# Ids, biases and gate weights in long rows turned on TensorE, and late inputs loaded behind the first stored batch

**Profile.** One profiled execution on the slowest core, in us unless ns is written; L12 is line 12 of the kernel. 1 busy time (PEld: TensorE's weight loads), 2 busy tenths in 40 slices (PEclk: granted clock), 3 DMA queues, 4 the chain that ended last, 5 costly groups with the idle time before them and its releaser, 6 DMA issues.

```text
span 308.5 us, 6743 instructions
## 1 busy us (share of the span) xinstructions
PE 257.5 (83%) x1913; PEld 229.7 (74%) x1913; DVE 113.7 (37%) x418; ACT 112.9 (37%) x416; POOL 147.8 (48%) x228
## 2 busy tenths in 40 slices
PE   7899972106799999999999999999999999458870
PEld 6677750004689899999999999988999999457750
DVE  7548888799511211101101111111101212103696
ACT  4354573200042342442342343342442342306860
POOL 5775521656495555454464554554464454510000
PEclk9999996555789999999999999999999999955995
DMA  4411220307892951765326136482177112268022
GB/s 77 77 28 38 71 68 1 104 0 194 216 261 64 274 138 48 213 189 154 113 84 168 51 94 162 123 251 73 56 199 213 48 46 58 47 142 297 26 78 102
DMA packets 44647, 35.81 MB, mean 116 GB/s; under 512 B 20178, under 2 KB 40420, under 8 KB 44628
## 3 DMA queue, kind: packets, MB, share of 16 engines
q1 hardware_dynamic: 40132, 25.46, 29.8%
q0 software_dynamic: 4496, 10.13, 11.9%
HBM read 28.06 MB, written 7.50 MB: 115 GB/s over the span
## 4 chain that ended last, share of the span: by engine, by line
PE 63%; DVE 16%; POOL 6%; issue 5%; ACT 4%; DMA 4%; POOLq 0%; DVEq 0%; SPq 0%; ACTq 0%
PE pY L1214 24%; PE pA L1198 15%; PE pA L1203 10%; DVE ys L896 3%; POOL h L510 2%; POOL xg L502 2%; DMA ys<-y_rows 2%; PE pA L1144 2%; DVE ys L997 2%; PE pY L1128 2%; DMA xg<-x_rows,token_i 2%; DVE ys L1002 1%; PE pY L1129 1%; PE pX L1188 1%; PE pX L1189 1%
## 5 line engine op out<-in xcount | busy, mean ns | idle before, releaser
L648 ACT ACTIVATE hT<-pA,b_s 128x128 f32<-128x128 f32 x234 | 64.6, 375 | 129.6 <-PE pA L1203 129.6
L1214 PE MATMUL pY<-W_s,hT 128*128 128x192 f32 x468 | 86.4, 335 | 0.0
L1214 PEld LDWEIGHTS pY<-W_s,hT 128*128 128x128 f32 x468 | 75.0, 190 | 4.6
L961 DVE COPY yo<-pY 128x192 f32<-128x192 f32 x39 | 14.0, 358 | 145.3 <-PE pY L1214 145.3
L522 POOL DMA_INDIRECT y_rows<-yo,dest_i x39 | 39.2, 1004 | 52.3 <-DVE yo L961 48.8
L1198 PE MATMUL pA<-xs,W_m 128*128 128x128 f32 x468 | 60.1, 280 | 1.1 <-DVE xs L951 1.1
L502 POOL DMA_INDIRECT xg<-x_rows,token_i x44 | 43.6, 992 | 35.1 <-POOL token_i L499 35.1
L1198 PEld LDWEIGHTS pA<-xs,W_m 128*128 128x128 f32 x468 | 56.4, 195 | 1.8 <-DVE xs L951 0.8
L1203 PE MATMUL pA<-xs,W_r 64*128 64x128 f32 x468 | 37.1, 292 | 0.0
L1203 PEld LDWEIGHTS pA<-xs,W_r 64*128 64x128 f32 x468 | 29.6, 190 | 4.8 <-issue 0.2
L456 POOL TENSOR_SCALAR x<-h,mu,rs 128x192 f32<-128x192 f32 x16 | 16.6, 1046 | 18.5 <-DVEq L855 10.3
(11 more groups left out here) (248 smaller groups left out, 302.8 us busy)
## 6 DMA issues: line engine op xcount, KB each, us to landing
W_s<-in_L_ffn_W_dram SPq DMA_DIRECT2D x15, 576.0 KB, 5.6
W_m<-in_L_ffn_W_dram SPq DMA_DIRECT2D x15, 384.0 KB, 3.3
ys<-y_rows SPq DMA_DIRECT2D x8, 384.0 KB, 7.7
W_r<-in_L_ffn_W_dram SPq DMA_DIRECT2D x30, 96.0 KB, 3.5
x_rows<-x SPq DMA_DIRECT2D x8, 192.0 KB, 2.0
out_dram<-ys SPq DMA_DIRECT2D x8, 192.0 KB, 1.9
xg<-x_rows,token_i POOLq DMA_INDIRECT x44
y_rows<-yo,dest_i POOLq DMA_INDIRECT x39, 2.4
```

Source lines behind the costliest of these rows:

```text
L648: ins = nc.scalar.activation(hT[v][:, j * P:(j + 1) * P], units(v, j), ACT.Gelu, bias=b1_s[u][:, j:j + 1])
L1214: mm = pe.matmul(pY[v][:, 0:D], hT[v][:, j * P:(j + 1) * P], W2_s[u][:, j, :], start=(j == 0), stop=(j == HC - 1))
```

**Timings so far.**

| what | value |
|---|---|
| measured time, median of 3 runs | 313.02 us (310.24 to 313.28) |
| profiled execution, its own time | 311.14 us |
| span of that execution | 308.5 us |
| PE busy in the span | 257.5 us (83%) |
| DVE busy | 113.7 us (37%) |
| ACT busy | 112.9 us (37%) |
| POOL busy | 147.8 us (48%) |

**Task.**

```python
h = embed_table[x] @ proj_up.T                          # x: 8 x 256 ids, table 12565 x 64, proj_up 192 x 64
n = layernorm(h)
q, k, v = n @ Wq.T + bq, n @ Wk.T + bk, n @ Wv.T + bv
h = h + ((q @ k.T) / sqrt(192)) @ v                     # linear: no softmax
n = layernorm(h)
pg, pe = softmax(n @ Wg + bg), softmax(n @ We + be)     # 4 groups, 4 experts in each
out = sum over the top 2 groups of pg * (top expert's pe * (gelu(n @ W1 + b1) @ W2 + b2))
y = out @ Wp + bp
return h + layernorm(y) * gamma + beta
```

**Patch.** The ids are loaded as 8 rows of 256, cast to float, turned on TensorE in two transposes and cast back to int32. The three biases are loaded as rows and turned into the columns that the products need. Wg and We are loaded as five rows of 768 values and turned in eight transposes, behind which TensorE waits for ScalarE's copy of them. The projection is loaded into a contiguous buffer and written twice by one copy. VectorE makes the identity earlier and clears lT, gv and bb behind the ids. The loads of gate_b, b2, Wp, bp, gamma and beta are issued behind the store of the first batch of x2. Below, declarations are left out.

```diff
@@ -242,6 +246,9 @@
         ps_b = pY[0][0:R1, 0:DL]
         ps_o = pY[1][:, 0:CB * DL].rearrange("p (c d) -> p c d", c=CB)
 
+        ps_ids = pA[0][:, 0:NT].rearrange("p (c b) -> p c b", c=CB)
+        ps_bias = pA[0][0:D // 2, 16:22].rearrange("p (a m) -> p a m", a=2)
+        ps_rows = pA[0][0:D // 2, 64:64 + 8 * C].rearrange("p (a e c) -> p a e c", a=2, e=4)
         ps_pr = pA[1][:, 0:D]
         ps_mean = pA[1][0:D // 2, 512:512 + RANK]
         ps_w = [ps[0:D // 2, 0:2 * D].rearrange("p (b n) -> p b n", b=2) for ps in (pX[0], pY[0], pY[1])]
...
@@ -339,19 +347,19 @@
         @block.sync
         def _(sp):
             with nc.allow_non_contiguous_dma(reason="small weights and ids"):
-                sp.dma_start(ids[:, :].rearrange("p (b c) -> p b c", c=CB),
-                             x.rearrange("b (p c) -> p b c", c=CB)).then_inc(ids_in, 16)
-                sp.dma_start(proj_s[:, :, 0, :], proj.rearrange("(p a) r -> p a r", a=2)).then_inc(proj_in, 16)
-                for n, (w, b) in enumerate(((Wv, bv), (Wk, bk), (Wq, bq))):
-                    sp.dma_start(vkq[:, n, :, 0:D], w.rearrange("(p a) d -> p a d", a=2)).then_inc(vkq_in, 16)
+                sp.dma_start(ids_row[:, :], x).then_inc(ids_in, 16)
+                sp.dma_start(proj_raw[:, :, :], proj.rearrange("(p a) r -> p a r", a=2)).then_inc(proj_in, 16)
                 for n, b in enumerate((bv, bk, bq)):
-                    sp.dma_start(vkq[:, n, :, D:D1], b.rearrange("(p a o) -> p a o", a=2, o=1)).then_inc(vkq_in, 16)
+                    sp.dma_start(bias_row[n:n + 1, :], b.rearrange("(o d) -> o d", o=1)).then_inc(bias_in, 16)
+                for n, w in enumerate((Wv, Wk, Wq)):
+                    sp.dma_start(vkq[:, n, :, :], w.rearrange("(p a) d -> p a d", a=2)).then_inc(vkq_in, 16)
+                sp.dma_start(gate_row[0:1, :], Wg.rearrange("(o d) e -> o (d e)", o=1)).then_inc(gate_in, 16)
+                sp.dma_start(gate_row[1:C, :], We.rearrange("g d e -> g (d e)")).then_inc(gate_in, 16)
                 sp.wait_ge(zeros, 1)
                 sp.dma_start(M2[RANK:R1, 0:D], bv.rearrange("(a d) -> a d", a=1)).then_inc(vkq_in, 16)
-                we = We.rearrange("g d e -> d g e")
-                sp.dma_start(gates[:, :, 0, :], Wg.rearrange("(p a) e -> p a e", a=2)).then_inc(gate_in, 16)
-                for a in range(2):
-                    sp.dma_start(gates[:, a, 1:C, :], we.rearrange("(p a) g e -> a p g e", a=2)[a]).then_inc(gate_in, 16)
+
+            def later_loads():
+
                 sp.dma_start(gate_b[:, 0, :], bg.partition_broadcast(P)).then_inc(gate_b_in, 16)
                 sp.dma_start(gate_b[:, 1:C, :], be.partition_broadcast(P)).then_inc(gate_b_in, 16)
                 sp.dma_start(b2_s[:, :], b2.rearrange("g e d -> (g e) d")).then_inc(b2_in, 16)
@@ -366,6 +374,8 @@
                 rows = slice(CB * b, CB * b + CB)
                 sp.dma_start(x_store[:, rows, 0:D], x2[:, rows, :]).then_inc(x2_out, 16)
                 sp.dma_start(x_store[:, rows, D:ROW], x2[:, rows, P:D]).then_inc(x2_out, 16)
+                if b == 0:
+                    later_loads()
 
 
             sp.wait_ge(b2p_ev, 1)
@@ -438,7 +448,7 @@
             iota = dict(allow_small_or_imprecise_dtypes=True)
             pool.iota(diff[:, :], [[1, P]], base=0, channel_multiplier=-1, **iota).then_inc(consts, 1)
             pool.iota(step_i[:, 0:1], [[0, 1]], base=0, channel_multiplier=1).then_inc(consts, 1)
-            pool.wait_ge(ids_in, 16)
+            pool.wait_ge(ids_ready, 1)
             for i in range(NT):
                 pool.indirect_dma_start(emb[:, i, :], None, table, bass.IndirectOffsetOnAxis(
                     ap=ids[:, i:i + 1].bitcast(U32), axis=0)).then_inc(gathered[i // CB], 16)
@@ -581,6 +591,8 @@
                     for m in range(3):
                         act.wait_ge(vkqT_mm, m + 1)
                         copy(vkqT[:, m, :, :], ps_w[m], vkqT_ev)
+                    act.wait_ge(rows_mm, 1)
+                    copy(gates[:, :, :, :].rearrange("p a c e -> p a e c"), ps_rows, rows_kept)
                 if stage(s, 2):
                     b = s - 2
                     act.wait_ge(gram_mm, b + 1)
@@ -699,7 +711,17 @@
                 dve.wait_ge(dve_done, made[0])
 
             nc.vector.memset(warm[:, :], 1.0).then_inc(warm_set, 1)
-            for buffer in (PcT, PT, M1T, M2, lT, gram, gv, bb):
+            dve.wait_ge(consts, 1)
+            nc.vector.tensor_scalar(ident[:, :], diff[:, :], 0.0, None, ALU.is_equal).then_inc(masks, 1)
+            for buffer in (PcT, PT):
+                nc.vector.memset(buffer[:], 0.0)
+            dve.wait_ge(ids_in, 16)
+            nc.vector.tensor_copy(ids_f[:, :], ids_row[:, :]).then_inc(ids_cast, 1)
+            for buffer in (M1T, M2, gram):
+                nc.vector.memset(buffer[:], 0.0)
+            dve.wait_ge(ids_mm, 1)
+            nc.vector.tensor_copy(ids[:, :].rearrange("p (b c) -> p c b", c=CB), ps_ids).then_inc(ids_ready, 1)
+            for buffer in (lT, gv, bb):
                 ins = nc.vector.memset(buffer[:], 0.0)
             ins.then_inc(zeros, 1)
             nc.vector.memset(ones[:, :], 1.0)
@@ -710,10 +732,9 @@
             nc.vector.memset(mean_w[:, :], 1.0 / D)
             link(nc.vector.memset(lh[:, :, :, RANK:R1], 1.0))
             nc.vector.memset(carry[:, :, 0:1], 0.0)
-            dve.wait_ge(consts, 1)
-            nc.vector.tensor_scalar(ident[:, :], diff[:, :], 0.0, None, ALU.is_equal).then_inc(masks, 1)
             dve.wait_ge(proj_in, 16)
-            nc.vector.tensor_copy(proj_s[:, :, 1, :], proj_s[:, :, 0, :]).then_inc(proj_twice, 1)
+            nc.vector.tensor_copy(proj_s[:, :, :, :], proj_raw[:, :, :].unsqueeze(2).to_broadcast([D // 2, 2, 2, RANK])).then_inc(
+                proj_twice, 1)
             nc.vector.tensor_scalar(before[:, :], diff[:, :], 0.0, -1.0, ALU.is_gt, ALU.add).then_inc(masks, 1)
 
             dve.wait_ge(consts, 2)
@@ -734,8 +755,8 @@
             dve.wait_ge(mean_mm, 1)
             nc.vector.tensor_tensor(Pc[:, :, :], proj_s[:, :, 0, :], ps_mean.unsqueeze(1).to_broadcast([D // 2, 2, RANK]),
                                     ALU.subtract).then_inc(Pc_done, 1)
-            dve.wait_ge(vkq_in, 112)
-            nc.vector.tensor_copy(vkqc[:, :, :, RANK:R1], vkq[:, :, :, D:D1]).then_inc(kq_bias, 1)
+            dve.wait_ge(bias_mm, 1)
+            nc.vector.tensor_copy(vkqc[:, :, :, RANK:R1], ps_bias.rearrange("p a m -> p m a").unsqueeze(3)).then_inc(kq_bias, 1)
 
             def root_input(n, ready):
 
@@ -1036,7 +1057,13 @@
                     pe.matmul(pX[0][:, 0:P], tile, tile, start=True, stop=True)
 
             pe.wait_ge(warm_set, 1)
-            fill_idle(8, warm[:, :])
+            fill_idle(4, warm[:, :])
+            pe.wait_ge(masks, 1)
+            pe.wait_ge(ids_cast, 1)
+            for c in range(CB):
+                mm = pe.transpose(ps_ids[:, c, :], ids_f[:, c:S:CB], ident[0:B, 0:B])
+            mm.then_inc(ids_mm, 1)
+            fill_idle(3, warm[:, :])
             pe.wait_ge(masks, 2)
             half = ident[0:D // 2, 0:D // 2]
             pe.wait_ge(proj_twice, 1)
@@ -1048,18 +1075,29 @@
                 mm = pe.matmul(ps_mean, mean_w[:, :], proj_s[:, a, 0, :], start=(a == 0), stop=(a == 1))
             mm.then_inc(mean_mm, 1)
 
+            pe.wait_ge(bias_in, 48)
+            pe.wait_ge(ids_ready, 1)
+            for a in range(2):
+                mm = pe.transpose(ps_bias[:, a, :], bias_row[:, a:D:2], ident[0:3, 0:3])
+            mm.then_inc(bias_mm, 1)
             fill_idle(3, ident[:, :])
 
             def turn_weights():
 
-                pe.wait_ge(vkq_in, 112)
+                pe.wait_ge(vkq_in, 64)
                 pe.wait_ge(PcT_done, 1)
                 for m in range(3):
                     for c in range(2):
                         for a in range(2):
                             mm = pe.transpose(ps_w[m][:, c, a * D // 2:(a + 1) * D // 2], vkq[:, m, a, c:D:2], half)
                     mm.then_inc(vkqT_mm, 1)
-                pe.wait_ge(gate_in, 48)
+                pe.wait_ge(gate_in, 32)
+                pe.wait_ge(kq_bias, 1)
+                for a in range(2):
+                    for e in range(4):
+                        mm = pe.transpose(ps_rows[:, a, e, :], gate_row[:, 4 * a + e:4 * D:8], ident[0:C, 0:C])
+                mm.then_inc(rows_mm, 1)
+                pe.wait_ge(rows_kept, 1)
                 pe.wait_ge(Pc_done, 1)
                 for a in range(2):
                     mm = pe.matmul(ps_gmean, mean_w[:, :], gates[:, a, :, :].rearrange("p c e -> p (c e)"),
```

More of the change, by code:

```diff
@@ L58, in lm_tower @@
     DR = D - P
-    D1 = D + 1
     R1 = RANK + 1
@@ L105, in lm_tower @@
         ids = sb("ids", [P, NT], I32)
+        ids_row = sb("ids_row", [B, S], I32)
+        ids_f = sb("ids_f", [B, S])
+        bias_row = sb("bias_row", [3, D])
+        gate_row = sb("gate_row", [C, 4 * D])
+        proj_raw = sb("proj_raw", [D // 2, 2, RANK])
```

(5 more changed lines are left out.)

**Estimate beforehand.** It took TensorE's chain of waits in the first 17 us as the bound: a delay there reaches the end. The sum was 313.0 + 1.2 + 0.7 = 314.9 us; it predicted 314.8 us, range 312.3 to 317.0.

**Outcome.**

| what | before | after |
|---|---|---|
| measured time, median of 10 runs each | 312.87 us (310.23 to 314.11) | 319.61 us (317.87 to 322.73) |
| profiled execution, its own time | 311.14 us | 321.89 us |
| span of that execution | 308.5 us | 320.0 us |
| PE busy in the span | 257.5 us | 267.7 us |

The account below looks back on a forecast made before the run.

Parts of the forecast that it names:

- the steps behind the cleared buffers: ScalarE's table loads, projT, PT and lowT follow the cleared-buffers signal, moved from 3.7 to about 5.0 us: about +1.2 us.
- VectorE behind the ids: At the start, VectorE waits for the ids until about 2.9 us and clears lT, gv, bb afterwards: about +1.2 us.
- The gathers: First gathers start 0.7 to 0.9 us later; first turned batch ready about 8.0 us, before lowT at 9.1: nothing more added.
- The gates through ScalarE: Before the second L1144, TensorE turns gates in eight transposes and waits for ScalarE's copy behind three vkqT copies: about +0.7 us.
- Both terms: The two added delays in the first 17 us: VectorE behind the ids, +1.2 us, and the gates through ScalarE, +0.7 us.
- Nothing comes back from the loads: No DMA in the chain of the first 20 us, so moving late loads and shortening rows should return nothing.
- The prediction's way to the other side: Small descriptors, DMA 77% busy at 4 to 6 us, delay first gathers and weights; long rows free 2 us or more: 312.5 us.

**Why the prediction was wrong.**

**The main cause: TensorE's clock.** TensorE starts slow in every kernel here; before the change it was fast when it turned the projection at 4.94 us. The change made it stand idle for 1.40 us, from 5.02 to 6.42 us, and it stayed slow up to about 12 us: the product with the projection (two records of 128x384) that took 0.91 us took 1.65 us. Then, from about 16 to 29 us, the granted clock was 0.50, that is 1.2 GHz, where the kernel before had 1.00, that is 2.4 GHz. The products of the weights, 28 matmul records, took 5.52 us instead of 2.99. With eight more idle-filling matmuls in two places of the changed kernel, and nothing else touched, the clock stayed at 1.00, the products took 2.99 us, and the time fell from 320.68 to 314.84 us (the kernel before took 311.38 us in that session). In the traces, the last step of choosing experts came 9.67 us later after the change, and with those fills 2.80 us later: 6.87 us of the 9.67 are the clock (6.74 us by a second profile of the changed kernel), of which 1.43 us fall before the products (which start at 16.30 us, and at 14.87 with the fills) and 5.44 us after.

The page "TensorE: Matmul & The Clock Gate" of the Trainium skill, section "What's actually happening", says that "the default state is throttled, and activity releases the throttle". The traces agree, by the durations: the first eight matmul records of the seven kernels that start with four such fills take 2.07 or 2.08 us, 0.26 us each, and later fills of the same size, from 7.47 us on in the kernel with both gaps filled, take 0.94 us for six, 0.16 each.

**The step that failed.** The prediction said that the steps behind the cleared buffers follow the delay "one for one": it took each step's duration from the kernel before and shifted it. The cost of TensorE's clock stood at nothing in its sum, without a reason. It never asked what the later start of the projection would leave TensorE doing in the meantime, though the change also cut the fills at the start from eight to four and three, and though a delay of 1.2 us for the projection, with no more fills than before, is the gap. The delay cost its own length, and what the idle time did to the clock cost 6.87 us.

**VectorE behind the ids.** It was forecast that VectorE would wait for the ids, clear lT, gv and bb only then, and so delay the projection, the table loads and the first lowT by 1.2 us. The mechanism was right: bb is cleared by 5.09 us instead of 3.72, 1.37 us later, and in a run with more fills and the gates loaded as before, at full speed in this part, the first product with the projection started at 9.70 us instead of 8.21. The term is 1.49 us, undersized by 0.3. The gathers do start later (3.94 us instead of 3.21), and, as forecast, nothing in the chain waits for them.

**The gates through ScalarE.** It was forecast that turning them in eight transposes, behind whose copy TensorE waits, costs 0.7 us. It costs 1.26 us: from the first to the second product with the projection it takes 2.84 us with the gates loaded as before and 4.10 us with them turned, both at full speed. The prediction had the copy of the gates stand behind ScalarE's three copies of vkqT. In the trace of the kernel with both gaps filled those end at 12.40 us, and the copy waits 0.23 us more, for the eight transposes (0.77 us in the chain), which were left out of the sum. And what follows was undersized: the copy (0.25 us), the gate means (0.52), the transpose (0.17) and the hand-overs (some 0.08) come to 1.02 us, not 0.7.

Both terms come to 2.75 us, beside the 1.9 forecast, and the kernel with both gaps filled, which pays them at full clock, showed 2.80 us in its trace and 3.46 us in its medians (314.84 beside 311.38). Added to the 312.87 us before, that would be some 316 us by our estimate: without the clock the time would have stayed in the forecast range of 312.3 to 317.0.

**Nothing comes back from the loads.** For the late loads this held. With the late inputs loaded early again, and the first gap filled in both, the kernel took 315.27 us beside 315.72, ratios 1.0168 and 1.0176, which these runs can't tell apart. The prediction's way to the other side, a crowd of loads holding back the first gathers, is real but hidden: TensorE waits 0.84 us for the first gathered rows before the change, 0.61 us with the late loads early again, and not at all in the changed kernel, yet the chain goes through ScalarE and not through that wait. The gates loaded in elements again brought no wait for a load either. The ids and the biases were not put back by themselves, so what their rows return or cost alone is not measured.

**What stays open.** How much of the half clock follows from which gap, and what decides whether it comes. In the kernel before, a gap of 1.84 us in its start, alone, brought slow matmuls up to about 10 us and a granted clock near 0.57 from 16 to 24 us; but the time rose only by 2.04 us (ratio 1.0049, interval 1.0008 to 1.0090). In the changed kernel with the first gap filled and the second left (1.11 us of waiting for lowT), a stretch of 0.57 stood between 20 and 24 us; with both filled there was none up to 50 us. So both places count. But the length of a gap is not the rule: with the first gap filled and the late loads early again the longest wait was 0.61 us, and the clock was 0.50 from 22 to 24 us, while the kernel before has a wait of 0.84 us and keeps 1.00. That idle time of TensorE at its start brings the half clock is shown, by taking fills out of the kernel before and by putting them into the changed one; how it adds up is not. Each kernel but the changed one was profiled once.

**What to carry to other kernels.**

When a change delays a step that TensorE waits for, the price can be the delay and, on top, what the idle time does to its clock (here 2.80 and 6.87 us): look at the idle fills around it, and size them anew. Compare the number of matmuls in equal windows and the granted clock, not the busy share, since an engine at half clock looks busier (267.7 us of busy time instead of 257.5). Moving loads that stand in no chain of waits returned nothing here; what was paid for the long rows was a chain of casts, turns and copies in front of the critical engine.

**What the runs showed of the hardware that was not expected.**

- The granted clock in the records is 1.00 from the start, though the matmuls of the first microseconds are slow: in the changed kernel two records of 128x384 took 1.65 us at 10 us with a recorded 1.00, and 1.56 us at 26 us with 0.50, against 0.91 us at 8 us in the kernel before. Durations have to be read beside the column.
- Most of the price comes late. The changed kernel's gap is at 5 to 6.4 us, its matmuls become fast at about 12 us, and the granted clock falls only at 16 us, while TensorE has been busy for 3.30 of the 4 us before. The two short waits just before that fall (0.33 and 0.37 us) stand in the kernel with both gaps filled too, where the clock stays at 1.00.
- The moment at which the matmuls become fast varies: the same eight fills, starting at 3.37 us, took 3.78, 3.62, 3.42 and 2.67 us in four kernels whose TensorE programs are alike up to there, each profiled once. The Trainium skill, "TensorE: Matmul & The Clock Gate", section "What's actually happening", tells of such variation from run to run; these traces agree in that the moment moved, though they are of four kernels and not of one.
